# Epsilon as a third triple of the variance aggregate in an eight-core decoder

## The edit

Each statistics tile gets nine elements rather than six: the last three are a constant triple (count 0, mean 0, moment P * EPS), set once by GpSimd, so that the aggregate gives the variance with epsilon in it. The additions of epsilon in the norms behind the layers go, and the layers lose the two columns, in the residual and in the statistics, and the factor for them. The first norm uses a triple with P * (EPS + 1) and subtracts 1.0 where epsilon was added.

```diff
-EPS_COLUMN = float(np.sqrt(P * EPS / 2))
-MORE_COLUMNS = float(np.sqrt(P / (P + 2)))
+EPS_MOMENT = float(P * EPS)
+PROBE = 1.0
+PROBE_MOMENT = float(P * (EPS + PROBE))
...
-    m.x_bias = two("x_bias", [P, P + 2])
-    m.x_stats = two("x_stats", [P, 6])
+    m.x_bias = two("x_bias", [P, P])
+    m.x_stats = two("x_stats", [P, 9])
...
     for b in range(B):
-        pool.memset(m.x_bias[b][:, P:P + 1], EPS_COLUMN).then_inc(s.eps_set, 1)
-        pool.memset(m.x_bias[b][:, P + 1:], -EPS_COLUMN).then_inc(s.eps_set, 1)
+        pool.memset(m.first_stats[b][:, 6:8], 0.0).then_inc(s.eps_set, 1)
+        pool.memset(m.first_stats[b][:, 8:9], PROBE_MOMENT).then_inc(s.eps_set, 1)
+        pool.memset(m.x_stats[b][:, 6:8], 0.0).then_inc(s.eps_set, 1)
+        pool.memset(m.x_stats[b][:, 8:9], EPS_MOMENT).then_inc(s.eps_set, 1)
+        pool.memset(m.stats[b][:, 6:8], 0.0).then_inc(s.eps_set, 1)
+        pool.memset(m.stats[b][:, 8:9], EPS_MOMENT).then_inc(s.eps_set, 1)
...
     def power2(b, n):
-        pool.wait_ge(s.moments[b], 3 * n + 3)
-        pool.tensor_tensor(m.rstd2[b][:, :], m.veps[b][:, :], m.minus_half[:, :], ALU.pow).then_inc(s.rstd2_done[b], 1)
+        pool.wait_ge(s.moments[b], 2 * n + 2)
+        pool.tensor_tensor(m.rstd2[b][:, :], m.mv[b][:, 1:2], m.minus_half[:, :], ALU.pow).then_inc(s.rstd2_done[b], 1)
...
     for b in range(B):
-        dve.bn_stats(m.x_stats[b][:, :], m.xin[:, b, :]).then_inc(s.x_stats_done[b], 1)
+        dve.bn_stats(m.first_stats[b][:, 0:6], m.xin[:, b, :]).then_inc(s.x_stats_done[b], 1)
+    dve.wait_ge(s.eps_set, 6 * B)
     for b in range(B):
         dve.wait_ge(s.x_stats_done[b], 1)
-        dve.bn_aggr(m.mv[b][:, :], m.x_stats[b][:, :]).then_inc(s.x_aggr_done, 1)
+        dve.bn_aggr(m.mv[b][:, :], m.first_stats[b][:, :]).then_inc(s.x_aggr_done, 1)
     for b in range(B):
         dve.wait_ge(s.x_aggr_done, b + 1)
-        dve.tensor_scalar(m.veps[b][:, :], m.mv[b][:, 1:2], EPS, None, ALU.add).then_inc(s.veps_done, 1)
-
+        dve.tensor_scalar(m.first_var[b][:, :], m.mv[b][:, 1:2], -PROBE, None, ALU.add).then_inc(s.probe_taken, 1)
     def moments(b, l):
...
-        dve.bn_stats(m.x_stats[b][:, :], m.banks[b][:, 0, 0:P + 2]).then_inc(s.x_stats_done[b], 1)
+        dve.bn_stats(m.x_stats[b][:, 0:6], tile(b, 0)).then_inc(s.x_stats_done[b], 1)
...
-            dve.tensor_scalar(m.xn[b][:, :], x, m.rstd[b][:, :], MORE_COLUMNS, ALU.mult, ALU.mult).then_inc(s.xn_ready[b], 1)
+            dve.tensor_scalar(m.xn[b][:, :], x, m.rstd[b][:, :], None, ALU.mult).then_inc(s.xn_ready[b], 1)
...
     def norm_moments(b, n, src):
 
-        dve.bn_stats(m.stats[b][:, :], src).then_inc(s.moments[b], 1)
-        dve.wait_ge(s.moments[b], 3 * n + 1)
+        dve.bn_stats(m.stats[b][:, 0:6], src).then_inc(s.moments[b], 1)
+        dve.wait_ge(s.moments[b], 2 * n + 1)
         dve.bn_aggr(m.mv[b][:, :], m.stats[b][:, :]).then_inc(s.moments[b], 1)
-        dve.wait_ge(s.moments[b], 3 * n + 2)
-        dve.tensor_scalar(m.veps[b][:, :], m.mv[b][:, 1:2], EPS, None, ALU.add).then_inc(s.moments[b], 1)
...
         norm_moments(b, n, tile(b, 1))
+        dve.wait_ge(s.moments[b], 2 * n + 2)
         dve.scalar_tensor_tensor(m.scaled[b][:, :], tile(b, 1), m.mv[b][:, 0:1], m.row[:, 3 * f + R_FG, :], ALU.subtract, ALU.mult)\
            .then_inc(s.scaled_ready[b], 1)
...
         pe.wait_ge(s.x_bias_ready[b], l + 1)
-        pe.wait_ge(s.eps_set, 2 * B)
-        pe.matmul(m.banks[b][:, 0, 0:P + 2], m.ident[:, :], m.x_bias[b][:, :], start=True, stop=False, skip_group_check=True)
+        pe.matmul(tile(b, 0), m.ident[:, :], m.x_bias[b][:, :], start=True, stop=False, skip_group_check=True)
```

More of the change, by code:

```diff
@@ L135, in allocate @@
     m.oT = two("oT", [P, P])
-    m.stats = two("stats", [P, 6])
+    m.stats = two("stats", [P, 9])
+    m.first_stats = two("first_stats", [P, 9])
+    m.first_var = two("first_var", [P, 1])
     m.mv = two("mv", [P, 2])
-    m.veps = two("veps", [P, 1])
     m.rstd2 = two("rstd2", [P, 1])
@@ L170, in semaphores @@
         "w_center b_center w_outc_set b_outc_set fill_set warm_done")
-    (s.x_aggr_done, s.veps_done, s.first_ready, s.cT_done, s.contextT_ready, s.cK_done, s.context_kT_ready, s.cV_done) = single(
-        "x_aggr_done veps_done first_ready cT_done contextT_ready cK_done context_kT_ready cV_done")
+    (s.x_aggr_done, s.probe_taken, s.first_ready, s.cT_done, s.contextT_ready, s.cK_done, s.context_kT_ready, s.cV_done) = single(
+        "x_aggr_done probe_taken first_ready cT_done contextT_ready cK_done context_kT_ready cV_done")
     (s.kT_cross_ready, s.v_cross_ready) = single(
@@ L297, in gpsimd_program @@
     for b in range(B):
-        pool.wait_ge(s.veps_done, b + 1)
-        pool.tensor_tensor(m.rstd[b][:, :], m.veps[b][:, :], m.minus_half[:, :], ALU.pow).then_inc(s.rstd_done[b], 1)
+        pool.wait_ge(s.probe_taken, b + 1)
+        pool.tensor_tensor(m.rstd[b][:, :], m.first_var[b][:, :], m.minus_half[:, :], ALU.pow).then_inc(s.rstd_done[b], 1)
     for b in range(B):
@@ L417, in norm @@
         elif l < DEPTH:
-            dve.tensor_scalar(m.xn[b][:, :], x, m.rstd[b][:, :], MORE_COLUMNS, ALU.mult, ALU.mult).then_inc(s.xn_ready[b], 1)
+            dve.tensor_scalar(m.xn[b][:, :], x, m.rstd[b][:, :], None, ALU.mult).then_inc(s.xn_ready[b], 1)
         else:
-            dve.tensor_scalar(m.x1[b][:, :], x, m.rstd[b][:, :], MORE_COLUMNS, ALU.mult, ALU.mult).then_inc(s.x1_ready[b], 1)
+            dve.tensor_scalar(m.x1[b][:, :], x, m.rstd[b][:, :], None, ALU.mult).then_inc(s.x1_ready[b], 1)
     def features(b, l):
```

## The program it belongs to

```python
def _layernorm(x, axis=-1, eps=1e-05):
    m = jnp.mean(x, axis=axis, keepdims=True)
    v = jnp.var(x, axis=axis, keepdims=True)
    return (x - m) / jnp.sqrt(v + eps)

for l in range(6):                       # linear attention
    h = layernorm(x, gamma[l], beta[l])
    q, k, v = split(h @ w_qkv[l])
    q = softmax(q, axis=1); k = softmax(k, axis=2)
    context = einsum('bic,bjc->bij', k, v)
    x = x + einsum('bic,bij->bjc', q, context) @ w_out[l] + b_out[l]
x  = norm(x + x_in)
y1 = layernorm(mha(context_input, x) ...)  # self, then cross attention, each with a norm
h  = relu(y @ f_w1 + f_b1) @ f_w2 + f_b2   # forward block, norm, norm of the sum
...                                        # second forward block, norm, norm of the sum
```

## Baseline

| | |
|---|---|
| time, median of 3 runs | 119.81 us (118.84 to 120.15) |
| span of the profiled execution (slowest core, core 2) | 118.6 us; the eight cores 112.1 to 118.6 |
| granted TensorE clock, cores 2 and 7 | 0.922 and 0.930; the six others 0.967 to 0.990 |
| busy: PE, DVE, ACT, POOL | 93.6, 63.5, 63.6, 36.4 us |
| chain that ended last, by engine | PE 56%, ACT 13%, DVE 13%, DMA 7%, issue 5%, POOL 2% |
| epsilon additions of the norms after the layers (L486) | 12, of 154 ns each |
| powers of those norms (L343) in that chain | at 100.67, 107.25, 108.99 and 113.95 us; the last of all starts at 115.70 |
| wait of the first layer for a transfer (b_out) | until 10.3 us |
| GpSimd's constants before the first norm | until about 3.05 us; its first power starts at 5.05 us |

### Its profile

The page is one execution under the profiler, slowest core; times in us unless marked ns, Lnnn a source line. Parts: engine busy times, 40 slices in busy tenths (PEclk is TensorE's granted clock), DMA queues, the critical chain, the costliest instruction groups (busy, mean ns, idle before and its releaser), DMA issues.

```text
span 118.6 us, 1949 instructions; the slowest of 8 cores (112.1 to 118.6 us)
## 1 busy us (share of the span) xinstructions
PE 93.6 (79%) x602; PEld 62.8 (53%) x610; DVE 63.5 (54%) x223; ACT 63.6 (54%) x232; POOL 36.4 (31%) x94
## 2 busy tenths in 40 slices
PE   6651988888888888779999998997998966499810
PEld 2130856666666756642396346445544745497600
DVE  0341176676666666553294479258357707415661
ACT  4024578996776667713474458486645570324400
POOL 7363544332235545452000013004002202623531
PEclk9985599999999999999559999999999999959997
DMA  2999887200000000000000000000000000000001
GB/s 56 234 200 318 253 239 214 74 21 0 0 0 0 0 0 6 0 0 0 0 3 0 0 6 0 0 3 0 6 0 0 0 0 0 0 6 0 0 0 44
DMA packets 5210, 4.99 MB, mean 42 GB/s; under 512 B 336, under 2 KB 4688, under 8 KB 5200
## 3 DMA queue, kind: packets, MB, share of 16 engines
q1 hardware_dynamic: 4912, 4.65, 14.3%
q10 hardware_dynamic: 288, 0.21, 0.7%
HBM read 4.73 MB, written 0.13 MB: 41 GB/s over the span
## 4 chain that ended last, share of the span: by engine, by line
PE 56%; ACT 13%; DVE 13%; DMA 7%; issue 5%; POOL 2%; SPq 1%; POOLq 1%
PE psum L775 14%; PE psum L913 12%; DMA b_out<-in_b_out 7%; PE psum L772 7%; PE psum L919 6%; ACT ek L613 5%; DVE hT L425 4%; PE psum L976 3%; ACT prob L705 3%; DVE nkmax L430 3%; PE psum L814 3%; PE psum L780 2%; PE psum L932 2%; ACT probT L732 2%; PE psum L941 2%
## 5 line engine op out<-in xcount | busy, mean ns | idle before, releaser
L705 ACT ACTIVATE prob<-psum,negmax 128x128 f32<-128x128 f32 x64 | 17.9, 376 | 14.0 <-DVE negmax L494 14.0
L343 POOL TENSOR_TENSOR rstd<-veps,minus_half 128x1 f32<-128x1 f32 x12 | 6.7, 558 | 46.1 <-DVE veps L486 46.1
L494 DVE TENSOR_REDUCE negmax<-psum 128x4 f32<-128x512 f32 x16 | 10.9, 690 | 14.8 <-PE psum L913 14.8
L913 PE MATMUL psum<-kT_heads,qT 32*128 32x512 f32 x32 | 14.4, 702 | 0.0
L267 POOL TENSOR_TENSOR rstd<-var,minus_half 128x1 f32<-128x1 f32 x12 | 6.6, 551 | 23.8 <-DVE var L405 23.8
L919 PE MATMUL psum<-ident,prob 128*128 128x128 f32 x64 | 11.5, 311 | 0.3
L919 PEld LDWEIGHTS psum<-ident,prob 128*128 128x128 f32 x64 | 7.9, 156 | 5.8 <-ACT prob L705 5.4
L780 PE MATMUL psum<-fill 128*128 128x512 bf16 x27 | 9.7, 462 | 1.2 <-DVE fill L384 1.2
L772 PE MATMUL psum<-ident,ek 128*128 128x128 f32 x12 | 4.1, 340 | 5.8 <-ACT ek L613 5.8
L775 PE MATMUL psum<-w_qkv,hT 128*128 128x128 f32 x24 | 6.2, 341 | 3.0 <-DVE hT L425 3.0
L425 DVE TENSOR_SCALAR hT<-psum,col 128x128 f32<-128x128 f32 x12 | 4.9, 410 | 6.0 <-PE psum L772 6.0
(11 more groups left out here) (128 smaller groups left out, 212.0 us busy)
## 6 DMA issues: line engine op xcount, KB each, us to landing
w<-in_w SPq DMA_DIRECT2D x2, 512.0 KB, 13.5
w_qkv<-in_w_qkv SPq DMA_DIRECT2D x1, 960.0 KB, 12.2
row<-in_rows SPq DMA_DIRECT2D x1, 896.0 KB, 16.6
w_att<-in_w_att SPq DMA_DIRECT2D x1, 512.0 KB, 16.2
w_out<-in_w_out SPq DMA_DIRECT2D x1, 384.0 KB, 6.3
b_out<-in_b_out SPq DMA_DIRECT2D x1, 384.0 KB, 8.5
w_qkv<-in_w_qkv ACTq DMA_DIRECT2D x1, 192.0 KB, 3.1
xin<-in_x SPq DMA_DIRECT2D x1, 128.0 KB, 3.4
```

The source lines that it names most:

```text
L494: dve.tensor_reduce(m.negmax[b][:, HS * r:HS * r + HS], m.banks[b][:, r, :].rearrange("p (j n) -> p j n", j=HS), AX.X, ALU.max, negate=Tru ...
L705: last = act.activation(m.prob[b][:, h, :], m.banks[b][:, r, P * j:P * j + P], ACT.Exp, bias=m.negmax[b][:, h:h + 1])
L913: pe.matmul(m.banks[b][:, r, :], m.qT[b][rows, :], m.kT_heads[t][b][rows, :, :], start=False, stop=True, skip_group_check=True).then_inc(s ...
```

## Forecast, written ahead of the run

The prediction took the kernel, where the change acts, as bound by latency, not an engine's throughput: 119.8 us less 1.0 for additions removed, plus about 0.25 for longer aggregates, gives about 119.0 us, range 118.0 to 120.0 us.

## On the chip

Run time went up by 1.2%.

| | before | changed |
|---|---|---|
| time, median of 5 | 119.81 us (118.84 to 121.27) | 120.52 us (119.65 to 120.90) |
| ratio to before, 95% interval | | 1.0123 (1.0067 to 1.0179) |
| profiled execution, slowest core | 118.6 us (core 2) | 117.8 us (core 0), own time 119.65 us |
| spans of the eight cores | 112.1 to 118.6 us | 114.2 to 117.8 us |

The first comparison puts the changed kernel 1.2% above the one before. Every ratio here leaves out the executions in which one die ran disturbed or whose time was over 1.5% above the fastest of their kernel, so that 1.0123 rests on three of the five changed executions, and the six ratios of the experiments, in their order, on 7 of 12, 5 of 12, 7 of 12, 6 of 12, 2 of 13 and 2 of 6. The medians are those of all executions.

What follows compares the result with a forecast made beforehand.

Steps and rivals of the forecast that it cites:

- Additions that go: Final chain of five norms: each power starts 0.19 us sooner without the addition of epsilon, in all about 1.0 us.
- The 0.07 us: First norm of the final chain: another norm's addition before it on VectorE also goes, worth some 0.07 us more.
- The longer aggregate in the layers: Twelve aggregates in the layers' loop: three more elements cost about 0.015 us each, 12 x 0.015 given back.
- The prediction's strongest rival: Loop and tail: a nine-element aggregate costs 0.1 us more, 12 x 0.1 and 5 x 0.1, time about 120.5 us.
- Nothing in the attention phase: Attention phase: no gain, since the power ends at 70.69 but the scaling waits for VectorE's maximum until 70.95.
- Nothing at the start: Kernel start: no cost, GpSimd's eight further constants fit in its idle time before the first norm.
- 119.8 - 1.0 + 0.25, about 119.0 us: Whole kernel: time before, less the additions' saving in the final chain, plus the longer aggregates' cost.
- the lower clock only as a way to a larger gain: Core 2's last forward blocks: a gain over 1% needs the lower clock to change with shorter gaps; chance 0.32.
- the late transfer of b_out: Kernel start: the first layer waits for a transfer anyway, so the eight further constants cost nothing; no size given.

Runs made afterwards that it cites:

- repeat: The changed kernel once more, no edit, against the kernel before: 119.62 us (118.33 to 120.56, 12 executions), ratio 0.9907 (0.9854 to 0.9960).
- third set: The changed kernel run again, no edit, against the kernel before: 120.42 us (117.92 to 120.75, 6 executions), ratio 0.9855 (0.9760 to 0.9950).
- run 6: Not a follow-up run: "run" is a verb here, the skill page has one kernel run 6, 11 or 14 slow matmuls; no change or time belongs to it.

## Afterwards

### Why the prediction missed, and which of its steps held

The prediction was 119.0 us, with a range of 118.0 to 120.0, and measured were 120.52 us and a ratio of 1.0123. What the change does to a core was foretold right; what failed was the step from a core to the time.

**Additions that go.** Foretold: five norms in the final chain, 0.19 us each, and 0.07 us for one addition that stood before another norm, about 1.0 us, less 5 x 0.015 for the longer aggregates, so 0.95 us. Measured from the last transposes of the attention phase to the end, on cores at full clock: 20.34 us before, 19.37 after, 0.97 us less. With only this part of the change the tail was 19.36 us and the kernel at a ratio of 0.9882 (0.9813 to 0.9951). The 0.07 us was not measured by itself.

**The longer aggregate in the layers.** Foretold: 0.015 us each, 12 in the loop, 0.18 us. Measured: 0.013 us each, and the stretch from the third half-step to those transposes went from 77.60 to 77.77 us, 0.17 us. The prediction's strongest rival, 0.1 us more for an aggregate, falls: it would have put 1.2 us on that stretch. It gave 120.5 us, and that this is nearly the measured time is chance.

**Nothing in the attention phase.** Held: the power ended earlier, and the scaling still came behind VectorE's maximum (70.91 us after, 70.95 before). The prediction has the maximum "through" at 70.95; its row runs to 71.03 and the scaling's starts within it, so what the rows show is the order on VectorE. With only the norms behind the layers changed, the additions of this phase were gone and the middle stayed at 77.58 to 77.69 us.

**Nothing at the start.** Held, as far as eight cores of each kernel show it: GpSimd's first power started at 4.92 to 6.07 us before and at 4.90 to 5.74 after, and ScalarE's first read of b_out came later than that on all of them.

**The step that failed: "119.8 - 1.0 + 0.25, about 119.0 us", with 1.0 us to either side.** Its first term was mis-sized: it took the median of three executions for the time of the kernel before, which had medians of 120.53 and 120.52 us in 35 and 16 further executions, with single ones from 118.77 to 121.45. With 120.5 in place of 119.8 the same sum gives about 119.8 us, and the changed kernel had 119.62 us in twelve more executions. The other 0.8 us up to 120.52 is the scatter of a set of five, of a size with the whole change, for which the sum had no term. The prediction named the lower clock only as a way to a larger gain, and the late transfer of b_out only as cover for the constants.

**The main cause of the measured outcome** is therefore not a cost that the traces show in the change. The time is that of the slowest of eight cores, and what makes a core the slowest is mostly TensorE at 1.2 GHz for part of the stretch from 54 to 62 us, and then how late its start was. The lower clock there makes the middle 79.84 rather than 77.60 us before, 80.0 rather than 77.77 after. That is 2.2 us, against the 0.8 us that the change saves, and it falls on other cores from one execution to the next: core 2 in the profiled execution before (and core 7 for a part), cores 0 and 1 in the changed one, core 1 in its repeat, cores 0, 3 and 4 in its third set. In the changed kernel core 5 ran the same instructions 0.03 to 0.04 us behind core 0 and kept the full clock. The start varies by as much again: ScalarE first read b_out between 8.01 and 10.30 us on the eight cores of the kernel before, and between 9.44 and 12.17 us on those of the changed one, which issues the transfer in the same way; in its repeat it was 7.96 to 10.63.

That the changed kernel's own part is a saving was shown by the stretches at full clock in the traces of every set, and by the twelve executions of the repeat (a ratio of 0.9907, 0.9854 to 0.9960). The six of the third set add little: their ratio of 0.9855 rests on two, and the median of all six is 0.1 us below the kernel before. All 23 executions of the changed kernel, the recorded five among them, have a median of 119.78 us and all 56 of the kernel before 120.48.

That the first five met long cores by chance is the best reading and is not shown, since only one of the five has a trace. In four of the five the slowest core had a mean clock of 0.955 or 0.956 and 118.6 to 119.1 us, by an estimate from traces of such cores a start of about 18.0 to 18.5 us and the lower clock in middle and tail; in the repeat it was one of twelve. Over all sets nine of 23 executions of the changed kernel were like that and eleven of 51 of the kernel before, so it isn't excluded that the change makes them somewhat more frequent.

TensorE went at different paces on cores with the same program at the start too: behind the transfer the same two 128x128 matmuls took 0.39 us on core 3 of the kernel before and 0.63 on core 5. For the start of a kernel the Trainium skill, page "TensorE: Matmul & The Clock Gate", section "What's actually happening", has one kernel run 6, 11 or 14 slow matmuls in different runs, and the traces here agree that it isn't fixed by the program. The same section puts the cost of that start at under 1% of a typical kernel's span. The stretch here lies in the middle of the kernel and comes on top of it; it costs 2.2 of 118 us, 1.9%.

One thing more stays open. With only the layers and the first norm changed the ratio was 1.0071 (1.0030 to 1.0113), from two of 13 executions, and the mean of all 13 was 0.3 us above the kernel before, where the trace of the fastest of them shows 0.15 us, 0.13%.

### What to carry to other kernels

An operation on one column in a serial chain between engines is worth its start-to-start distance, 0.19 us here, only where it lies on that chain; behind a busy engine it is worth nothing. When the time is the slowest of eight cores and a stretch at the lower clock costs more than the change moves, compare the same stretch on cores with the same clock, in every core of the trace, before believing a ratio from five executions. And price the baseline's own scatter into the range: here single executions of one kernel lay 2.7 us apart. Look also at how many executions a ratio rests on: here two were the fastest two of six.

### What the runs showed of the hardware

- An aggregate over nine elements, three of them the constant triple, took 196 ns where one over six took 182 (186 and 173 in the layers), some 4 to 5 ns for an element.
- TensorE's matmuls can run at the slow pace while the granted clock of the records says full. On core 5 of the changed kernel the clock is 1.00 from 8 to 16 us, yet two 128x128 matmuls at 11.92 us took 0.63 us, as long as on its core 4, whose recorded clock was 0.50 from 12 to 14 us. The same two took 0.38 us on a core of the changed kernel with ten more fills at the start, at a recorded 1.00 as well:

```profile
11.92 0.63 PE L780 MATMUL psum<-vT,ekT 128*128 128x128 f32 x2
```

```profile
12.03 0.38 PE L781 MATMUL psum<-vT,ekT 128*128 128x128 f32 x2
```

- Fill matmuls meant to keep TensorE awake cost more where they run at the lower clock: ten took 3.85 us on one core of the kernel before, and the transpose behind them started 3.3 us after its input was written (9.46 to 12.79 us).
